# Steps of the experts in pairs, one bank and one activation per expert, and a new order of the first chunk

**Profiler page.** The page is one execution under the profiler, slowest core; times in us unless marked ns, Lnnn a source line. Parts: engine busy times, 40 slices in busy tenths (PEclk is TensorE's granted clock), DMA queues, the critical chain, the costliest instruction groups (busy, mean ns, idle before and its releaser), DMA issues.

```text
span 169.6 us, 4275 instructions
## 1 busy us (share of the span) xinstructions
PE 162.7 (96%) x1353; PEld 160.0 (94%) x1353; DVE 131.2 (77%) x583; ACT 88.9 (52%) x249; POOL 50.6 (30%) x85
## 2 busy tenths in 40 slices
PE   7999999999999999999999999999999999999970
PEld 7999999899999999999999999999999999999960
DVE  2766759599998898798888987997679887876452
ACT  3232660394586557635864676478543854364510
POOL 6330623350452604416214053062013511301001
PEclk9999999999999999999999999999999999999996
DMA  3439910000000000000110001000000011000101
GB/s 84 103 85 323 259 34 4 0 0 0 4 4 0 6 0 0 6 0 0 31 37 2 0 0 35 0 0 23 14 2 0 4 33 31 4 0 0 31 4 31
DMA packets 8437, 5.06 MB, mean 30 GB/s; under 512 B 1624, under 2 KB 7904, under 8 KB 8416
## 3 DMA queue, kind: packets, MB, share of 16 engines
q1 hardware_dynamic: 8352, 4.79, 10.2%
q0 software_dynamic: 64, 0.00, 0.0%
HBM read 3.74 MB, written 1.05 MB: 28 GB/s over the span
## 4 chain that ended last, share of the span: by engine, by line
PE 61%; DVE 1%; POOLq 0%; issue 0%; DVEq 0%
PE D L596 28%; PE Z L582 7%; PE Z L583 7%; PE Z L584 7%; PE KR L452 4%; PE AT L452 3%; PE QK L452 2%; PE TV L452 1%; PE AT L449 1%; PE QK L449 1%; DVE res L898 1%; POOLq L37 0%; PE TV L449 0%; DVE stats L632 0%; DVE res L647 0%
## 5 line engine op out<-in xcount | busy, mean ns | idle before, releaser
L596 PE MATMUL D<-w_sb,hid 128*128 128x128 f32 x512 | 67.5, 276 | 0.0
L413 ACT ACTIVATE hid<-Z 128x256 f32<-128x256 f32 x128 | 46.3, 383 | 39.3 <-PE Z L584 39.0
L596 PEld LDWEIGHTS D<-w_sb,hid 128*128 128x128 f32 x512 | 62.1, 192 | 0.0
L898 DVE SCALAR_TENSOR_TENSOR res<-D,gates,res 128x128 f32<-128x128 f32 x128 | 38.8, 345 | 12.4 <-PE D L596 11.5
L582 PE MATMUL Z<-x_hi,w_hi 128*128 128x256 f32 x128 | 42.1, 329 | 0.0
L244 POOL TENSOR_TENSOR rstd<-var_eps,neg_half 128x2 f32<-128x2 f32 (+1 forms) x32 | 25.9, 809 | 39.8 <-DVE var_eps L642 38.9
L583 PE MATMUL Z<-x_lo,w_hi 128*128 128x256 f32 x128 | 36.0, 281 | 0.0
L584 PE MATMUL Z<-x_hi,w_lo 128*128 128x256 f32 x128 | 35.9, 281 | 0.0
L456 PE MATMUL D<-ones 128*128 128x128 f32 x188 | 25.4, 293 | 1.0 <-POOL ones L209 1.0
L456 PEld LDWEIGHTS D<-ones 128*128 128x128 f32 x188 | 24.3, 208 | 1.1 <-POOL ones L209 1.0
L582 PEld LDWEIGHTS Z<-x_hi,w_hi 128*128 128x128 f32 x128 | 24.3, 190 | 0.4 <-issue 0.2
(11 more groups left out here) (105 smaller groups left out, 218.5 us busy)
## 6 DMA issues: line engine op xcount, KB each, us to landing
x_rows<-in_L_attn_x SPq DMA_DIRECT2D x8, 128.0 KB, 4.8
w_sb<-in_L_ffn_w SPq DMA_DIRECT2D x1, 1024.0 KB, 7.3
out<-res SPq DMA_DIRECT2D x8, 128.0 KB, 1.8
att_w<-in_L_ffn_in_proj_w SPq DMA_DIRECT2D x1, 192.0 KB
mix_w<-in_L_attn_Wk SPq DMA_DIRECT2D x1, 64.0 KB, 2.2
mix_w<-in_L_attn_Wv SPq DMA_DIRECT2D x1, 64.0 KB, 2.4
mix_w<-in_L_attn_Wr SPq DMA_DIRECT2D x1, 64.0 KB, 2.3
mix_w<-in_L_attn_Wo SPq DMA_DIRECT2D x1, 64.0 KB, 2.3
```

The source lines that it names most:

```text
L413: nc.scalar.activation(hid[:, k % HG, t, 0:width], Z[t][:, 0:width], ACT.Gelu).then_inc(hid_set, 1)
L596: last = nc.tensor.matmul(D[k % 2][:, b * P:(b + 1) * P], hid[:, k % HG, t, b * P:(b + 1) * P], w2_sb[:, e, t, :], start=(t == 0), stop=(t ...
L898: last = dve.scalar_tensor_tensor(out=res[:, c, b, :], in0=D[k % 2][:, n * P:(n + 1) * P], scalar=gates[:, c, b, e:e + 1], in1=res[:, c, b ...
```

**Timings so far.**

| what | before |
|---|---|
| median time | 170.84 us |
| profiled execution, its own time | 171.29 us |
| its span | 169.6 us |
| TensorE matmul busy | 162.7 us (96%) |
| VectorE busy | 131.2 us (77%) |
| ScalarE busy | 88.9 us (52%) |
| GpSimd busy | 50.6 us (30%) |
| constant products, records and busy | 188, 25.4 us |
| VectorE busy between 60 and 80 us | 17.9 of 20 us |
| mean granted TensorE clock | 0.99 |

**Computes.**

```python
x = L0_attn_x                                        # (2, 1024, 128), float32
x = layernorm(x + mix(x)); x = layernorm(x + ffn(x))
# mix: xn = layernorm(x)*gamma + beta;  k, v, r = xn @ Wk.T, xn @ Wv.T, xn @ Wr.T
#   kv = k*v;  csum = cumsum(kv * td**t) over time;  wkv = tf*kv + td*shift(csum)
#   out = (sigmoid(r) * wkv) @ Wo.T                  # td, tf = sigmoid of two vectors of 128
# ffn: attention with 16 heads of 8 over the axis of length 2 (causal), out projection, x1 = x + attn
#   hn2 = layernorm(x1)*w + b;  rp = softmax(hn2 @ router_w.T);  the best 2 of 8 gates are kept
#   y = sum over 8 experts of (gelu(hn2 @ w1[e]) * gate[e]) @ w2[e];  w1[e] 128x256, w2[e] 256x128
#   result x1 + y
```

**Patch.** Each expert's up step now writes both halves of 128 hidden features into one PSUM bank (the banks Z0 and Z1 alternate by expert) and one activation of 512 columns reads it, where each half had its own bank and its own activation of 256 columns. TensorE's list mostly has two up steps and then two down steps, where it alternated one and one. The first up step of a chunk begins once the high part of the tokens is there, and waits for the low part ahead of its third product. The calls of `keep_busy` add up to 39 products, where they added up to 94. In chunk 0, VectorE writes the rows of the second norm from mean and inverse deviation (ScalarE did so with a shift made by GpSimd), and VectorE multiplies by the decays (GpSimd did). The products of k and r, and those of the attention, are grouped and placed in other banks, with semaphores of their own, the third norm's statistics are taken per batch, and the lists of all four engines are in a new order. Shown are the core and the head of each list.

```diff
-        hid = sb("hid", [P, HG, FT, 2 * N])
+        hid = sb("hid", [P, HG, FT, N])
...
@@ -250,8 +254,17 @@
 
             def rstd1(c):
                 wait(pool, xp_set, c + 1 - R)
-                wait(pool, hn_set, c + 1 - R)
+                if c == R:
+                    pool.wait_ge(hn_first_set, 1)
+                wait(pool, hn_set, c - R)
                 to_rstd(c, 1, 2)
+
+            def rstd1_first():
+                to_rstd(0, 1)
+
+            def rstd1_second():
+                pool.wait_ge(ln_var[1], 1)
+                pool.tensor_tensor(rstd[:, 1, 0, 1], var_eps[:, 1, 0, 1], neg_half[:, 1], ALU.pow).then_inc(rstd1_both, 1)
...
-            wkv_ins(0); rstd0(1); negate_mean(0); rstd1(0); shifts(0); wkv_ins(1); xb_rows(0); rstd0(2); res_rows(0)
-            rstd2(0); negate_mean(1); rstd1(1); shifts(1); rstd0(3); wkv_ins(2); xb_rows(1); res_rows(1); rstd2(1)
...
+            rstd0(1); negate_mean(0); rstd1_first(); rstd1_second(); shifts(0); xb_rows(0); rstd0(2); wkv_ins(1)
+            res_rows(0); rstd2(0); negate_mean(1); rstd1(1); shifts(1); xb_rows(1); wkv_ins(2); rstd0(3)
...
-            def gelu(k, t):
-                width = tokens(k)[2]
-                act.wait_ge(z_made, FT * k + t + 1)
+            def gelu(k):
+                act.wait_ge(z_made, k + 1)
                 wait(act, down_done, k - HG + 1)
-                nc.scalar.activation(hid[:, k % HG, t, 0:width], Z[t][:, 0:width], ACT.Gelu).then_inc(hid_set, 1)
-
...
-            mix_weights(); xnT_cols(0); k_copy(0); r_gate(0); att_weights(); rout_weights(); value_out_weights()
-            xnT_cols(1); high_w1(0); k_copy(1); hn_rows(0); xp_rows(0); hnT_cols(0); r_gate(1); high_w1(1)
-            high_w1(2); q_copy(0); high_w1(3); score_tanh(0); xnT_cols(2); hn2T_cols(0); high_x(0); k_copy(2)
-            logits_copy(0); hn_rows(1); gelu(0, 0); gelu(0, 1); hnT_cols(1); route_tanh(0); xp_rows(1); gelu(1, 0)
...
+            mix_weights(); xnT_cols(0); k_copy(0); att_weights(); rout_weights(); r_gate(0); value_out_weights()
+            high_w1(0); xnT_cols(1); hnT_cols(0); xp_rows(0); q_copy(0); high_w1(1); k_copy(1); score_tanh(0)
+            high_w1(2); r_gate(1); high_w1(3); hn2T_cols(0); high_x(0); logits_copy(0); gelu(0); gelu(1)
+            route_tanh(0); hn_rows(1); xp_rows(1); hnT_cols(1); xnT_cols(2); gelu(2); q_copy(1); gelu(3); k_copy(2)
...
-            def make_kr(c):
+            def make_k(c):
                 if c == 0:
                     pe.wait_ge(mix_wT_set, 1)
                 pe.wait_ge(xnT_set, c + 1)
                 wait(pe, u_set, c)
-                project(KR[:, 0:N], mix_wT[:, 0, :], xnT[:, c % R, :])
-                project(KR[:, N:2 * N], mix_wT[:, 2, :], xnT[:, c % R, :]).then_inc(kr_made, 1)
+                project(KR[:, 0:N], mix_wT[:, 0, :], xnT[:, c % R, :]).then_inc(k_made, 1)
...
+            def make_r(c):
+                pe.wait_ge(k_set, c + 1)
+                project(KR[:, N:2 * N], mix_wT[:, 2, :], xnT[:, c % R, :]).then_inc(r_made, 1)
+
             def make_mix(c):
                 pe.wait_ge(mixed_set, c + 1)
-                pe.wait_ge(k_set, c + 1)
                 for b in range(B):
                     last = project(KR[:, b * P:(b + 1) * P], mixed[:, c % R, b * P:(b + 1) * P], mix_wT[:, 3, :])
                 last.then_inc(mix_made, 1)
...
             def up(k):
-                e = k % E
-                first, end, width = tokens(k)
-                if e == 0:
-                    pe.wait_ge(x_lo_set, end)
+                e, c = k % E, k // E
                 if k < E:
                     pe.wait_ge(w1_lo_set, e + 1)
                 if k == 0:
                     pe.wait_ge(value_out_set, 1)
                     pe.wait_ge(att_b_set, 1)
-                hi = x_hi[:, first:end, :].rearrange("p c n -> p (c n)")
-                lo = x_lo[:, first:end, :].rearrange("p c n -> p (c n)")
+                hi, lo, z = x_hi[:, c, :], x_lo[:, c, :], Z[k % 2]
+                wait(pe, hid_set, k - 1)
+                if e == 0:
+                    pe.wait_ge(x_hi_set, c + 1)
+                    for t in range(FT):
+                        f = slice(t * P, (t + 1) * P)
+                        nc.tensor.matmul(z[:, t * N:(t + 1) * N], w1_hi[:, e, f], hi, start=True, stop=False)
+                        nc.tensor.matmul(z[:, t * N:(t + 1) * N], w1_lo[:, e, f], hi, start=False, stop=False)
+                        if t == 0:
+                            pe.wait_ge(x_lo_set, c + 1)
+                        last = nc.tensor.matmul(z[:, t * N:(t + 1) * N], w1_hi[:, e, f], lo, start=False, stop=True)
+                    last.then_inc(z_made, 1)
+                    return
                 for t in range(FT):
-                    wait(pe, hid_set, FT * (k - 1) + t + 1)
-                    z = Z[t][:, 0:width]
                     f = slice(t * P, (t + 1) * P)
-                    nc.tensor.matmul(z, w1_hi[:, e, f], hi, start=True, stop=False)
-                    nc.tensor.matmul(z, w1_hi[:, e, f], lo, start=False, stop=False)
-                    nc.tensor.matmul(z, w1_lo[:, e, f], hi, start=False, stop=True).then_inc(z_made, 1)
+                    nc.tensor.matmul(z[:, t * N:(t + 1) * N], w1_hi[:, e, f], hi, start=True, stop=False)
+                    nc.tensor.matmul(z[:, t * N:(t + 1) * N], w1_hi[:, e, f], lo, start=False, stop=False)
+                    last = nc.tensor.matmul(z[:, t * N:(t + 1) * N], w1_lo[:, e, f], hi, start=False, stop=True)
+                last.then_inc(z_made, 1)
...
             def down(k):
                 e = k % E
-                width = tokens(k)[2]
                 if k == 0:
                     pe.wait_ge(ld_w2, 16)
                     pe.wait_ge(rout_wT_set, 1)
-                pe.wait_ge(hid_set, FT * (k + 1))
+                pe.wait_ge(hid_set, k + 1)
...
-            begin_busy(14); turn_mix_weights(); turn_xn(0); keep_busy(7); make_kr(0); make_v(0); turn_att_weights()
-            turn_rout_weights(); keep_busy(4); fold_value_out(); keep_busy(6); fold_att_bias(); keep_busy(6)
-            make_mix(0); turn_xn(1); keep_busy(4); make_kr(1); make_v(1); keep_busy(11); turn_hn(0); keep_busy(11)
-            make_kq(0); make_vo(0); keep_busy(2); make_mix(1); make_score(0); keep_busy(5); make_att(0)
-            keep_busy(23); turn_xn(2); keep_busy(1); turn_hn2(0); make_kr(2); make_logits(0); make_v(2); up(0)
-            turn_hn(1); up(1); down(0); make_kq(1); make_vo(1); up(2); make_score(1); down(1); up(3); down(2)
-            make_mix(2); up(4); make_att(1); down(3); up(5); down(4); turn_xn(3); up(6); down(5); turn_hn2(1); up(7)
...
+            begin_busy(7); turn_mix_weights(); turn_xn(0); keep_busy(3); make_v(0); make_k(0); turn_att_weights()
+            turn_rout_weights(); make_r(0); fold_value_out(); keep_busy(4); fold_att_bias(); keep_busy(1)
+            make_mix(0); keep_busy(8); turn_xn(1); keep_busy(1); turn_hn(0); make_v(1); make_qo(0); make_kv(0)
+            make_k(1); make_score(0); make_r(1); make_att(0); keep_busy(14); turn_hn2(0); keep_busy(1); make_mix(1)
+            make_logits(0); up(0); up(1); up(2); up(3); turn_xn(2); down(0); turn_hn(1); down(1); make_qo(1)
+            make_kv(1); make_v(2); make_k(2); make_score(1); up(4); make_r(2); make_att(1); up(5); up(6); down(2)
+            up(7); down(3); turn_hn2(1); down(4); make_mix(2); make_logits(1); turn_xn(3); down(5); up(8); make_v(3)
+            up(9); make_k(3); up(10); up(11); turn_hn(2); down(6); down(7); make_qo(2); make_r(3); up(12)
+            make_kv(2); up(13); make_score(2); down(8); down(9); make_att(2); up(14); up(15); down(10); turn_xn(4)
...
+            def wkv_in_first():
+                dve.wait_ge(tab_step, TAB_STEPS)
+                dve.wait_ge(kv_set, 1)
+                dve.tensor_tensor(wkv_in[:, 0], kv[:, 0],
+                                  decay_tab[:, 0:TB].rearrange("p (o t) -> p o t", o=1).to_broadcast([P, B, TB]),
+                                  ALU.mult).then_inc(wkv_in0_set, 1)
+
...
+            def hn_first():
+                normalize(hn[:, 0], u_rows[:, 0], 0, 1, hn_first_set)
...
+            def stats2_of(c, b):
+                dve.wait_ge((x1_begun, x1_set)[b], c + 1)
+                wait(dve, ln2_moments[b], c + 1 - R)
+                dve.bn_stats(stats[:, 2, c % R, b, :], x1[:, c % R, b, :]).then_inc(ln2_stats[b], 1)
+
+            def moments2_of(c, b):
                 wait(dve, hn2_set, c + 1 - R)
-                moments_of(c, 2)
+                dve.wait_ge(ln2_stats[b], c + 1)
+                dve.bn_aggr(moments[:, 2, c % R, b, :], stats[:, 2, c % R, b, :]).then_inc(ln2_moments[b], 1)
 
...
-            stats0(1); kv_product(0); moments0(1); variance0(1); scan(0); wkv_sum(0); mix_gated(0); xn_rows(1)
-            att_bias_rows(); u_sum(0); stats1(0); moments1(0); variance1(0); low_w1(0); kv_product(1); low_w1(1)
```

(115 more changed lines are left out.)

171 lines of the change are left out of this document (53 added, 118 removed).

**Effect.** The edit saved 2.3% of the run time.

The changed kernel takes 166.89 us (median of 4 runs, 166.39 to 167.16) against 170.78 us before: ratio 0.9769, 95% interval 0.9743 to 0.9794. That is 3.9 us; the prediction had 8.1. The profiled executions differ by more than the medians: 171.29 and 166.39 us, with spans of 169.6 and 164.7 us. The profiled execution of the changed kernel is the fastest of its four.

A forecast was written before the change was run, and what follows sets the result against it. TensorE was taken to set the time from the first up step on, with chunk 0's dependent chain setting that start. Sum: 170.84 - 10.3 + 1.5 + 0.7 = 162.7 us, between 159.5 and 166.5.

The forecast's parts named there:

- the cut of the queue: TensorE's list ahead of the first up step: 94 constant products cut to 39 take away 12.7 us, not all coming back.
- the walk along chunk 0's chain: Ahead of the first up step, link by link: it begins at 23.5 to 24.5 us, about 10.3 us earlier.
- the guess of the early links: Chunk 0: mix product at about 12.0 us instead of 15.09; normalised rows turned at 15.3 instead of 20.43.
- the next term: Chunk 0, turned rows to second normalised rows: about 6.5 us against 9.6, with ScalarE's weight casts between its links.
- chunk 2's products: Chunk 2's turn, k, v and r products come after the first up step instead of before: 1.5 us back.
- new waits: Dense part: 0.7 us allowed for steps that wait, as VectorE gets the same adds earlier.
- the pairing: Up and down steps of the dense part: pairing them brings nothing itself.
- the last 5.5 us: The tail of the kernel, forecast to stay as it was.
- The strongest way to a slower kernel: Clock at half in first 25 us and TensorE waiting some 1.5 us in every chunk: 172.5 us; slower had chance 0.04.

**Why the prediction was right in its direction and wrong in its size.**

**What made the kernel faster.** The cut of the constant products in TensorE's in-order list, from 94 to 39, took the kernel from 170.78 to 166.89 us. With that cut alone and every real step in the old order, the kernel before took 166.75 us, against 166.89 with the whole change; with the whole change but all 94 constants in place it took 172.63 us, 1.0% slower than before. The products stood ahead of chunk 0's links: with the cut alone the first up step began at 29.85 us instead of 34.28, and the dense part, from there to the end of the last down step, kept its length (129.6 against 129.8 us). The rest of the change, new order, VectorE's two steps in chunk 0, one bank and one activation per expert and pairs of steps, gives nothing on top of that, taken together; its parts were not run one by one. It brings the start 3.3 us further forward, to 26.51, and has 3.1 us more to do from there (132.7 us). Predicted were 162.7 us, between 159.5 and 166.5: the right sign, and the cut of the queue as the main cause, but twice the gain.

**The step that failed: the walk along chunk 0's chain.** The prediction put the first up step at 23.5 to 24.5 us, 10.3 earlier; it came at 26.51, 7.8 earlier. Its first links were guessed at 12.0 us (mix product) and 15.3 us (turn of the second norm's rows) and measured 13.29 and 17.02. Two causes, each hiding the other: TensorE ran at half its pace until 10.1 us, since with fewer constants at the begin it paused 0.66 us for a weight load, so that the gated mix was ready only at 13.05 us; and the bias fold ahead of the mix product waited for a load until 12.77 us. Closing the pause alone changed nothing (166.99 us). Removing both brought these links to 11.90 and 15.73 us, near to the prediction, and the first up step still came at 26.68. So the guess of the early links, though 1.7 us off, was not what decided. What failed is the next term, 6.5 us from that turn to the second set of normalised rows (the third norm's), for which the prediction looked at ScalarE's weight casts and put VectorE's own list at nothing. It measured 7.6 us in the changed kernel (17.02 to 24.62), and 9.05 us (15.73 to 24.78) when the turn came early. In the latter kernel VectorE waited 1.60 us, until 17.48, for a load of x in front of chunk 0's subtraction, and from there it was nearly always busy (9.4 of 10 us between 20 and 30 us). Moving that wait and two casts of ScalarE out of the way did not free the chain either: the third norm's rows came at 24.57 us. In that kernel the attention product began at 19.98 instead of 21.29 us, but VectorE came to the add behind it only at 21.39 instead of 21.89, with statistics of chunk 2, a product of chunk 1 and the other batch's sum ahead of it in its list. An exact split of this stretch between VectorE's order and the chain's own length stays open.

**The dense part.** Predicted were 1.5 us for chunk 2's products, now behind the start, and 0.7 us for new waits; measured are 2.9 us in all. The 1.5 fit: the part after the start has the eight records of that turn, k, r and v more. The waits come to 1.4 instead of 0.7. The reason given, VectorE getting the same work in less time, is wrong: with all 94 constants in place and the start back at 32.47 us the dense part was just as long (132.8 us). It is a property of the rest of the change. By the starts of records, the largest waits are 0.24 us before the third up step (which needs the first activation of a whole bank), 0.29 us at 39.2 us for chunk 1's normalised rows, 0.23 us at 51.0 us and 0.14 us at 69.7 us, 0.9 us together; the rest lies in pieces too small to name.

**The ledger.** An earlier start less chunk 2's products less new waits: 10.3 - 1.5 - 0.7 = 8.1 us was predicted; the spans say 7.8 - 1.5 - 1.4 = 4.9, and the medians 3.9. The last 1.0 us is scatter between executions: the profiled one of before was 0.5 above its median and that of after 0.5 below.

**What was right.** An expert's up and down step still take 1.60 us; the pairing brings nothing in TensorE's pitch (it was not run alone); the last 5.5 us are the same. The strongest way to a slower kernel, as the prediction told it, had two parts: half the clock in the first 25 us, and 1.5 us of waiting in every chunk. A part of the first happened: TensorE stayed at half pace until 10.1 us instead of 5.8. Closing that gained nothing, as the wait for the bias load lay behind it. The second did not happen: the waits came to 1.4 us over all eight chunks. The 172.5 us put on this way were not added up; 1.5 us in each of eight chunks alone is 12 us.

**What to carry to other kernels.**

Filling in an in-order queue costs time wherever a link of the critical chain becomes ready while the filling is still running; count it against the moment at which the next real step is ready, and keep only what bridges the waits. When a chain runs through several in-order lists, a walk along its links gives a lower bound: price also what stands ahead of each link in its own list, above all steps that wait for loads of other work. And when an earlier start is bought by postponing work of the engine that bounds the rest, take that work off the gain at once.

**What the runs showed of the hardware.**

- A pause of 0.66 us, 3.4 us after TensorE's first product, put off the full pace by 2 to 6 us. The two kernels that had it came to the full pace at 8.8 and 10.1 us, the five without it between 4.4 and 6.6 us; two more constant products in place of the pause brought one of the two from 10.1 to 4.5 us.
- In a busy stretch later, the clock fell to 0.50 behind pauses of 2.60 and 1.65 us with 0.7 us of work between them, and the records went from 0.12 to 0.21 us apart for about 2 us of up steps. A single pause of 2.13 us in another kernel left it at 1.00. The Trainium skill ("TensorE: Matmul & The Clock Gate", "Why this matters for your kernels") says that an idle gap between bursts of matmuls, when it is long enough, puts the array back to half rate; the trace agrees on the fall, but here each of the two pauses was shorter than the gap that the page names.
- The granted clock read 1.00 while the first records ran at half pace, before the change and after it, as the trace has no record of the clock ahead of its rise; the later fall is on record with 0.50. In the front, the distance between records has to be read instead.
